# A fused transformer block in which the weights of later stages are made beside the first rows, and the hand-over between its two phases is re-dealt

## What was changed

- The first block keeps the loads, the constants and the first two row sums; the other derived weights move into the second block as functions of `later_weights`, called between the pieces of rows 0 and 1. Their buffers lie in `xe` and `xn1_t`, which the experts use later. The 14 loads of the rest of `x` move to the head of the second block's SP program.
- The first load of the stacks goes in two pieces: units 0 and 1 of 8 first, with a semaphore of their own.
- The last expert items of the second block are dealt anew: 4 fewer between the quads, 9 instead of 12 in the tail, and 7 in the first step of the third block, at chosen slots; in that step the gates come ahead of the keys. The step after it starts at the same item as before.
- The logits of the first group of queries are made in two parts: those over the first 12 of 16 key tiles at the end of the step that makes keys 2, those over the last 4 where all 16 were made.

```diff
sp.dma_start(x_sb[:, :, 1, :], x_in[1]).then_inc(t.second_x_loaded, 16)
                 for dst, src in attn_loads:
-                    sp.dma_start(dst, src).then_inc(s_attn, 16)
-                for s in range(2, S):
-                    sp.dma_start(x_sb[:, :, s, :], x_in[s]).then_inc(t.rest_x_loaded, 16)
+                    sp.dma_start(dst, src).then_inc(w.s_attn, 16)
...
-                act.wait_ge(s_pe, 3)
-                act.activation(junk[:, 0:384], pa[:, 0:384], ACT.Square, accum_out=norms[:, 0:1]).then_inc(s_act, 1)
-                act.wait_ge(s_act, 1)
-                act.activation(junk[:, 0:D], pb[:, 0:D], ACT.Square, accum_out=norms[:, 1:2]).then_inc(s_act, 1)
-
...
+                    act.dma_start(dst, src).then_inc(w.s_ffn, 16)
 
...
+def later_weights(t, m, sem):
...
+    xe = m.xe
+    w.blocks = xe[:, 0, :].rearrange("p (n h) -> p n h", h=H)
+    w.wq_t, w.bq_rep, w.wout, w.up_row = (xe[:, 1, n * P:(n + 1) * P] for n in range(4))
+    small = xe[:, 2, :]
...
+    def pe_norms(pe, pa, pb, pc):
+        pe.matmul(pa[:, 0:384], w.wu_rep[:, 0, :], t.w_qkv[:, :], start=True, stop=True).then_inc(s_norms, 1)
+        pe.matmul(pb[:, 0:D], w.wu_rep[:, 1, :], t.w_proj[:, :], start=True, stop=True).then_inc(s_norms, 1)
+        pe.matmul(pc[:, 0:2], t.ones[:, :], w.junk2[:, 0:2], start=True, stop=True).then_inc(s_norms, 1)
+
+    def pe_turn_queries(pe, pd):
+        pe.wait_ge(w.s_attn, 16 * w.attn_loads)
+        pe.transpose(pd[:, 0:P], t.w_at[:, 0:D], t.ident[:, :]).then_inc(s_turned, 1)
+
+    def pe_kink_weights(pe, pa, pb, pd):
+        pe.wait_ge(s_blocks, 3)
+        wide = w.blocks[:, :, :].rearrange("p n h -> p (n h)")
+        pe.matmul(pa[:, :], w.wq_t[:, :], wide, start=True, stop=True).then_inc(s_wide, 1)
+        pe.matmul(pb[:, :], w.bq_rep[:, :], wide, start=True, stop=True).then_inc(s_wide, 1)
+        pe.wait_ge(w.s_ffn, 16 * w.ffn_loads)
+        pe.matmul(pd[:, 224:225], w.wout[0:M2, :], w.b2_col[:, :], start=True, stop=True).then_inc(s_wide, 1)
+
+    def a_squares(act, pa, pb):
+        act.wait_ge(s_norms, 3)
+        act.activation(w.junk[:, 0:384], pa[:, 0:384], ACT.Square, accum_out=w.norms[:, 0:1]).then_inc(s_squares, 1)
+        act.wait_ge(s_squares, 1)
+        act.activation(w.junk[:, 0:D], pb[:, 0:D], ACT.Square, accum_out=w.norms[:, 1:2]).then_inc(s_squares, 1)
+
+    def p_norm_root(pool):
+        pool.wait_ge(s_ratio, 2)
+        pool.tensor_tensor(w.norms[:, 4:6], w.norms[:, 2:4], w.half[:, :], ALU.pow).then_inc(s_root, 1)
+
+    def v_scale_first(dve, pc):
+        dve.wait_ge(s_squares, 2)
+        dve.reciprocal(w.norms[:, 6:8], w.norms[:, 0:2]).then_inc(s_ratio, 1)
+        dve.wait_ge(s_ratio, 1)
+        dve.tensor_tensor(w.norms[:, 2:4], pc[:, 0:2], w.norms[:, 6:8], ALU.mult).then_inc(s_ratio, 1)
+        dve.wait_ge(s_root, 1)
+        dve.tensor_tensor(w.sigma[:, :], w.norms[:, 4:6], w.sigma[:, :], ALU.mult).then_inc(s_ratio, 1)
+        dve.wait_ge(s_ratio, 3)
+        dve.tensor_scalar(t.w_qkv[:, :], t.w_qkv[:, :], w.sigma[:, 0:1], None, ALU.mult).then_inc(w.s_scaled, 1)
+        dve.tensor_scalar(t.w_proj[:, :], t.w_proj[:, :], w.sigma[:, 1:2], None, ALU.mult).then_inc(w.s_scaled, 1)
+
+    def v_kinks(dve, pd):
+        pe_rep, kink = w.pe_rep, w.kink
+        dve.wait_ge(w.s_attn, 16 * w.attn_loads)
...
+        dve.tensor_tensor(w.blocks[:, :, :], kink[:, :].unsqueeze(2).broadcast_to([P, 2 * NPOS, H]),
+                          w.head_of[:, :].unsqueeze(1).broadcast_to([P, 2 * NPOS, H]), ALU.mult).then_inc(s_blocks, 1)
+        dve.tensor_scalar(w.bq_rep[:, :], t.ones[:, :], w.bq_col[:, 0:1], None, ALU.mult).then_inc(s_blocks, 1)
+        dve.wait_ge(s_turned, 1)
+        dve.tensor_copy(w.wq_t[:, :], pd[:, 0:P]).then_inc(s_blocks, 1)
+
+    def v_kinks_copied(dve, pa, pb):
+        dve.wait_ge(s_wide, 2)
+        dve.tensor_copy(t.w_kink[:, :], pa[:, :])
+        dve.tensor_copy(t.b_kink[:, :], pb[:, :]).then_inc(w.s_done, 1)
+
+    def v_inner_weights(dve, pd):
+        dve.wait_ge(w.s_ffn, 16 * w.ffn_loads)
+        for odd in range(2):
+            half_of = slice(M2 * odd, M2 * odd + M2)
+            by_j = lambda v: v[half_of, :].rearrange("m (k two) -> m k two", two=2)[:, :, odd]
+            dve.tensor_copy(t.s_in[half_of, :], by_j(w.w1_in))
+            dve.scalar_tensor_tensor(t.b_in[half_of, :], by_j(w.w1_in), w.bin_col[half_of, 0:1], by_j(w.b1_in),
+                                     ALU.mult, ALU.add)
+            dve.tensor_tensor(t.w_out[half_of, :, :], w.wout[half_of, :].unsqueeze(1).broadcast_to([M2, K2, D]),
+                              by_j(w.w2_in).unsqueeze(2).broadcast_to([M2, K2, D]), ALU.mult)
+        dve.wait_ge(s_wide, 3)
+        dve.tensor_tensor(t.b_out[:, :], pd[:, 224:225], w.bout_col[:, :], ALU.add).then_inc(w.s_done, 1)
+
...
-EARLY_ITEMS = 4 * E * EARLY + 20
-TAIL_ITEMS = 12
+EARLY_ITEMS = 4 * E * EARLY + 16
+TAIL_ITEMS = 9
+GATE_ITEMS = 7
+GATE_SLOTS = [0, 1, 2, 11, 13, 16, 22]
...
-            if w == 0 and s == 0:
+            if b == 0 and w == 0 and s == 0:
+                pe.wait_ge(s_first_stack, 64)
+            elif s == 0 and w == (1 if b == 0 else 0):
                 pe.wait_ge(s_stack, 64 * b + 64)
...
+        def d_rest_of_x(sp):
+            x_in = a["L0_attn_batch"].rearrange("s (c p) d -> s p c d", p=P)
+            for b in range(2, S):
+                sp.dma_start(x_t[:, :, b, :], x_in[b]).then_inc(t.rest_x_loaded, 16)
+
+        def d_load_first(sp):
+
+            await_(sp, passed["sync"], s_written["q"], 96)
+            await_(sp, passed["sync"], s_written["k"], 96)
+            for units, done in ((slice(0, 2), s_first_stack), (slice(2, PAIRS), s_stack)):
+                for k, stack in (("q", t.q_stack), ("k", t.k_stack)):
+                    src = scratch[k].rearrange("(u e) r d n -> e (r d) u n", e=2)
+                    for e in range(2):
+                        sp.dma_start(stack[64 * e:64 * e + KS, 0, units, :], src[e][:, units, :]).then_inc(done, 16)
...
                 pe.sem_inc(s_av, 4)
-                for piece in range(3):
+                w_later.pe_norms(pe, st_bank[:, 0, :], st_bank[:, 1, :], o_bank)
+                w_later.pe_turn_queries(pe, h_bank)
+                pe_project_in(pe, 0, 0, fill_no(-1, "row0_in0"))
+                pe.wait_ge(w_later.s_scaled, 2)
+                for piece in range(1, 3):
                     pe_project_in(pe, 0, piece, fill_no(-1, f"row0_in{piece}"))
                 pe_project_values(pe, fill_no(-1, "in0"))
                 pe.wait_ge(s_vext, 1)
+                w_later.pe_kink_weights(pe, st_bank[:, 0, :], st_bank[:, 1, :], h_bank)
                 for piece in range(3):
                     pe_project_in(pe, 1, piece, fill_no(-1, f"in{piece}"))
+                pe.wait_ge(w_later.s_done, 2)
                 for g in range(2 * UNITS):
                     pe_scores(pe, 0, 0, g // UNITS, g % UNITS)
                     if g == 7:
...
                 v_norm_in(dve, 0)
+                w_later.v_scale_first(dve, o_bank)
+                w_later.v_kinks(dve, h_bank)
                 v_first_part(dve, own, 0, "q", fill_no(-1, "row0_in1"))
                 v_first_part(dve, own, 0, "k", fill_no(-1, "row0_in2"))
                 dve.wait_ge(t.second_x_loaded, 16)
                 v_stats(dve, own, lambda c: x_t[:, c, 1, :], stats, mv, "in")
                 v_norm_in(dve, 1)
+                w_later.v_kinks_copied(dve, st_bank[:, 0, :], st_bank[:, 1, :])
                 v_first_part(dve, own, 1, "q", fill_no(-1, "in1"))
                 v_first_part(dve, own, 1, "k", fill_no(-1, "in2"))
+                w_later.v_inner_weights(dve, h_bank)
                 for g in range(2 * UNITS):
                     v_maxima(dve, 0, g // UNITS, g % UNITS)
                 for b in range(S):
             def _(act):
                 act.sem_inc(s_exp, 1)
...
+                w_later.a_squares(act, st_bank[:, 0, :], st_bank[:, 1, :])
                 a_copy_misc(act, xn_t[:, :], fill_no(-1, "row0_in0"))
...
+                w_later.p_norm_root(pool)
                 p_parts(pool, 0, "q", fill_no(-1, "row0_in1"))
...
+                d_rest_of_x(sp)
                 d_write(sp, 0, "q")
                 d_write(sp, 0, "k")
-                d_load(sp, 0, 0)
+                d_load_first(sp)
                 m.d_biases(sp)
+                await_(sp, passed["sync"], s_first_stack, 64)
                 await_(sp, passed["sync"], s_stack, 64)
                 d_write(sp, 1, "q")
                 d_write(sp, 1, "k")
...
-        self.slots = (ATTEND_SLOTS if attend is not None else list(range(items)))[:items]
+        self.slots = (slots or (ATTEND_SLOTS if attend is not None else list(range(items))))[:items]
...
     item = EARLY_ITEMS + TAIL_ITEMS
-    steps = [Step(item, 0, keys=0, gates=7), Step(item, 16, summed=6, keys=1, gates=8),
-             Step(item + 16, 16, keys=2)]
+    steps = [Step(item, GATE_ITEMS, late_keys=0, gates=7, slots=GATE_SLOTS)]
```

(121 more changed lines are left out.)

56 lines of the change are left out of this document (19 added, 37 removed).

## The computation

```python
x = L0_attn_batch                                   # (16, 512, 128)
x = x + ln(causal_attention_16_heads(ln(x)))        # spectral-norm weights; 16 batch rows of 512 positions
x = x + ln(moe(ln(x)))                              # 8 experts, top 2 of 8, hidden 512, y * mask, mean
x = x + ln(cope_attention(ln(x)))                   # over the 16 batch rows at each of 512 positions:
    # logits = q.k * scale;  gates = sigmoid(logits);  pos = reversed cumsum of gates
    # logits += interpolated (q @ pos_emb) at pos;  softmax;  @ v;  @ Wo
x = x + ln(per_channel_ffn(ln(x)))                  # 64 channels x 16 inner units
```

## Where the time went without the edit

| what | value |
|---|---|
| median of 3 runs | 2402.4 us (2401.48 to 2403.11) |
| profiled execution: its time, its span | 2407.32 us, 2405.6 us |
| busy share of the span: PE, DVE, ACT, POOL | 85%, 73%, 46%, 36% |
| busy in 1060 to 1080 us: PE, DVE, ACT | 17.63, 0.55, 10.27 us |
| busy in 1100 to 1120 us: PE, DVE, ACT | 10.60, 2.58, 6.17 us |
| busy in 1120 to 1140 us: PE, DVE, ACT | 9.26, 5.28, 3.61 us |
| busy in 1400 to 1500 us: PE, DVE, ACT | 88.80, 94.12, 38.38 us |
| granted TensorE clock, share of full: 1080 to 1100, 1100 to 1120, 1120 to 1140, 1140 to 1160 us | 1.00, 0.68, 0.56, 1.00 |
| first block ends, first score matmul, second block ends, first logits of the third | 31.1, 64.4, 1102.7, 1225.9 us |

### One profiled run, no edit

How to read it: one execution, slowest core, us unless ns; L and a number is a source line. 1 busy time by engine, 2 the same in 40 slices (tenths; PEclk the granted TensorE clock), 3 DMA queues, 4 the chain that set the end, 5 groups by cost and what they waited for, 6 DMA issues and landing times. The chain is left out here.

```text
span 2405.6 us, 38024 instructions
## 1 busy us (share of the span) xinstructions
PE 2048.5 (85%) x12661; PEld 1243.2 (52%) x12661; DVE 1763.1 (73%) x4613; ACT 1108.7 (46%) x1861; POOL 860.3 (36%) x1366
## 2 busy tenths in 40 slices
PE   3588999999999999996979889998899986777765
PEld 1133555555555555554756666766666763443333
DVE  3677666666666666631069999998999999999883
ACT  0344555555555555552443334443334334555552
POOL 3233444444444444332123444334343432122221
PEclk9988999999999999997989999999999998988886
DMA  5533323233333322100000000100000000000000
GB/s 135 114 77 80 77 54 81 63 72 72 72 72 72 72 67 60 37 2 36 36 8 29 36 1 36 36 18 19 1 36 36 1 1 1 14 14 9 9 14 13
DMA packets 87813, 101.21 MB, mean 42 GB/s; under 512 B 11065, under 2 KB 82369, under 8 KB 83521
## 3 DMA queue, kind: packets, MB, share of 16 engines
q1 hardware_dynamic: 80770, 94.42, 15.8%
q10 hardware_dynamic: 6848, 4.36, 0.7%
HBM read 68.35 MB, written 29.62 MB: 41 GB/s over the span
## 5 line engine op out<-in xcount | busy, mean ns | idle before, releaser
L783 DVE CUSTOM_DVE_ANT_0 scores<-scores,causal 128x512 f32<-128x512 f32 (+3 forms) x1024 | 475.3, 521 | 316.1 <-PE scores L643 314.6
L493 PEld LDWEIGHTS experts_bank<-w,hidden 128*128 128x128 f32 x4096 | 526.9, 194 | 181.7 <-issue 145.7
L493 PE MATMUL experts_bank<-w,hidden 128*128 128x128 f32 x4096 | 558.3, 281 | 11.4 <-ACT hidden L481 11.4
L984 POOL TENSOR_SCALAR_AFFINE_SELECT probs<-probs 128x256 f32<-128x256 f32 (+1 forms) x448 | 191.2, 441 | 536.1 <-ACT probs L898 532.1
L898 ACT ACTIVATE probs<-turned 128x1024 f32<-128x1024 f32 x320 | 326.4, 1020 | 81.7 <-PE turned L663 54.1
L475 PE MATMUL rest_bank<-xe,w 128*128 128x512 f32 x576 | 306.3, 619 | 56.8 <-ACT hidden L481 47.5
L481 ACT ACTIVATE hidden<-rest_bank 128x512 f32<-128x512 f32 x288 | 169.8, 594 | 368.4 <-PE rest_bank L475 207.4
L464 POOL TENSOR_TENSOR xe<-xn_t,mask_all 128x512 f32<-128x512 f32 x128 | 229.8, 1804 | 175.5 <-ACT xn_t L452 87.3
L481 ACT ACTIVATE hidden<-hidden_bank 128x512 f32<-128x512 f32 x224 | 133.5, 596 | 298.5 <-PE hidden_bank L475 166.6
L475 PE MATMUL hidden_bank<-xe,w 128*128 128x512 f32 x448 | 232.0, 600 | 0.0
L1433 PE MATMUL rest_bank<-hidden,w_out 128*128 128x512 f32 x256 | 143.7, 693 | 51.8 <-ACT hidden L1749 51.7
(11 more groups left out here) (255 smaller groups left out, 3058.9 us busy)
## 6 DMA issues: line engine op xcount, KB each, us to landing
mask_all<-mask_scratch SPq DMA_DIRECT2D x32, 1024.0 KB, 4.9
stack_q<-parts_q SPq DMA_DIRECT2D x96, 128.0 KB, 2.4
stack_k<-parts_k SPq DMA_DIRECT2D x96, 128.0 KB, 2.4
q_stack<-stack_q SPq DMA_DIRECT2D x32, 384.0 KB, 5.7
k_stack<-stack_k SPq DMA_DIRECT2D x32, 384.0 KB, 9.2
x<-in_L_attn_batch_dram SPq DMA_DIRECT2D x16, 256.0 KB, 5.1
w<-in_L_ffn_W_dram ACTq DMA_DIRECT2D x16, 256.0 KB, 3.2
out_dram<-x SPq DMA_DIRECT2D x16, 256.0 KB, 2.3
```

What stands on the lines that cost most here:

```text
L493: mm = pe.matmul(bank[:, n * P:(n + 1) * P], m.hidden[:, q % 4, n * P:(n + 1) * P], t.w2[:, k, :], start=False, stop=(k == E * F - 1), ski ...
L783: ins = dve.tensor_tensor_reduce(scores, scores, t.causal[:, N - width:N], 1.0, LOWEST, ALU.add, ALU.max, mx[:, w % 2, e, p, qt:qt + 1])
L984: pool.affine_select(out=diagonals, in_=diagonals, compare_op=ALU.is_ge, fill=0.0, base=0, pattern=[[0, heads.stop - heads.start], [1, P]] ...
```

## Forecast, written ahead of the run

The prediction took engines waiting for a chain, not throughput, as the bound at three places. Gains of 15 + 17 + 12 = 44 us gave 2358 us, between 2347 and 2371.

## Timing with the edit

Run time went down by 1.6%.

The changed kernel takes 2363.25 us (median of 4 runs, 2357.31 to 2367.2); the kernel before took 2401.94 us (median of 4, 2397.64 to 2403.11). The ratio is 0.984, with a 95% interval of 0.9815 to 0.9866: 38.7 us less, where 44 us less (2358 us) was forecast.

What follows compares the result with a forecast made beforehand.

Steps and rivals of the forecast that it cites:

- The start: Before the first score: derived weights moved beside rows 0 and 1 bring it from 64.4 to near 49 us; gain 15 us.
- The hand-over: Between second and third block: barrier about 11 us earlier, then 5 + 1 us to the first weighted rows; gain 17 us.
- TensorE kept busy: From the barrier to the first weighted rows: seven expert items there keep TensorE busy, worth 1 us of the 17.
- The first logits: Before the first logits in the third block: part of them moves into VectorE's 36.5 us wait; gain 12 us.
- three quarters of the eight operations move into that hole: First logits: of eight VectorE operations (18.3 us), 13.7 us move into the 36.5 us wait for the experts' total.
- TensorE takes back about 2 us: Steps behind the first logits: TensorE, 89% busy with fewer items done ahead, takes back about 2 us of the gain.
- The rival: Row 0: 3.7 MB of row loads ahead of stack writes delay it, experts swallow the rest; about 2410 us, slower 0.01.

## Afterwards

### Why the prediction was right, and which term was mis-sized

The main cause of the gain of 38.7 us is that two chains, before the first score and at the barrier between the second and third block, no longer leave TensorE without other work beside them. With the old start put back the kernel took 2383.88 us against 2363.54, 20.3 us more; with the old hand-over put back it took 2379.44 us, 15.9 us more. The early logits bring only 2.9 us: with all logits made at once again it took 2366.41 us. Part of the closeness to the forecast of 44 us is luck: the start brought 5 us more than forecast, which hides more than half of the 9 us by which the logits fell short.

- **The start, forecast as 15 us: right in mechanism, 20.3 us in size.** The forecast was that derived weights made beside rows 0 and 1 bring row 0's statistics 17 us forward, and that the first score then waits for the last derived weight, near 49 us. In the trace the statistics move from 31.14 to 14.28 us and the first score from 64.37 to 47.08 us, released by that weight. 17.3 us are shown there (the first score came at 46.8 to 48.6 us in six traces with the new start), and they last through all sixteen rows to the end. The remaining 3 us are within what the rows vary by from run to run.
- **The hand-over, forecast as 17 us: right, 15.9 us.** The forecast was 11 us ahead of the barrier, since seven expert items leave that stretch, and behind it 5 us for the gates ahead of the keys and 1 us for a TensorE kept busy. Ahead of the barrier, the last row itself (from the addition of row 14 to that of row 15) took 42.4 and 40.9 us in two traces of the changed kernel instead of 45.7, and from the last output row to the work behind the barrier it takes 2.1 us instead of 7.7: 8.9 to 10.4 us. Behind it, the way to the first weighted rows took 27.8 us before, 22.1 us with the gates first and no items beside them, and 21.0 us with the seven items: 5.7 and 1.1 us. The kernel with the gates first and the seven items back ahead of the barrier took 2377.84 us, 14.3 us more than with them beside the chain.
- **"TensorE kept busy", forecast as 1 us: the mechanism is shown.** With the items the granted clock stays at 1.00, the 2.4 GHz level, from the barrier to the first items of the next group of tiles, and three hidden products take 3.02 us; without them it is 0.50 to 0.59 in the same stretches, at or near the 1.2 GHz level, after waits such as one of 6.08 us, and the same three take 5.48 us. So the items cost the chain nothing, it was even 1.1 us shorter with them (21.0 against 22.1 us). The Trainium skill, TensorE: Matmul & The Clock Gate, Part 1, says that a monitor sets the array's clock to one of these two levels by how busy the array has lately been; by that rule the trace agrees.
- **The first logits, forecast as 12 us: mis-sized, 2.9 us.** The step that failed is "three quarters of the eight operations move into that hole". The 36.5 us for which VectorE waited for the experts' total were read as free from their beginning. But the logits need the queries, which TensorE makes late in that step: they were copied at 1160.9 us, 4.4 us before the experts' total was ready at 1165.3. The trace of the kernel before had the same 4.4 us between the two copies. From then on the early logits (14.3 us) held VectorE, and the total, on which the last keys and then the last logits wait, was taken 10.2 us late, at 1175.45 us. Against the kernel with all logits at once, 12.8 us less stand behind the last keys (5.8 us in place of 18.6; the forecast had 13.7), and the last keys come 10.3 us later: 2.5 us are left. Of these 2.4 went to a wait for the sigmoid, whose ScalarE instruction stands behind relus that TensorE paces, where before it was the logits that came last; 1.0 us came back in three VectorE products that took 2.3 us in place of 3.4. The trace shows 1.1 us of net gain at the first peak of the softmax, the medians 2.9; runs of one kernel lie 2.5 to 4 us apart, so the two do not contradict each other.
- **"TensorE takes back about 2 us" of it: right in size, 2.4 us, by another way.** The forecast had TensorE short of time over the later steps, since fewer items are done ahead of them. What is seen is the wait for the sigmoid above, in the first step alone; a loss over the later steps is not shown, as they vary by 6 us from trace to trace.
- **The rival, that row loads ahead of the stack writes hold up row 0: did not happen.** The writes of row 0's parts were issued at 27.54 us against 43.12 before, and what ended the wait for the first score was a derived weight.

That the loss was the collision and no limit further back was shown by a kernel in which the same early logits stand behind the statistics of the total: it took 2358.53 us, 5.0 us less than the changed kernel, and reached the first softmax peak 7.1 us sooner, counted from the last output row. After that peak it took 1129.0 us, the changed kernel 1126.6 and 1128.5 in two traces. Seen from the end: start, hand-over and logits add to 39.1 us, 38.7 were measured, closer than the intervals of the parts warrant.

Left open: how the 17.3 us shown at the first score divide between moving the derived weights and loading the stacks in two pieces (no kernel had one without the other; since the first score waited for a derived weight, the first piece ended no later than that), and the remaining 3 us of the start. An estimate for the first: in the kernel before it took 11.7 us from the issue of the stack loads (52.63 us) to the score that waited for them; from their issue at 37.05 us in the changed kernel the same would end at 48.8 us, 1.7 us behind the measured 47.1. By that the two pieces bring at most some 2 us, and the moved weights the rest.

### What to carry to other kernels

Idle time of an engine can be used only from the moment at which the inputs of the moved work are there: read when the last of them is written, not how long the engine waits, and ask what comes out of the wait first, for the moved work stands ahead of it. Work laid beside a latency-bound chain can be free and more than free on TensorE, as it also holds the clock that the chain's own products run at. Place moved work behind the first link of the chain that an engine serves, where it waits for others.

### What the runs showed of the hardware

- A GpSimd operation on 128x4 elements that takes 0.24 us took 1.54 us when it was issued 0.28 us into a VectorE product of two tensors in SBUF (1168.27 to 1170.0 us), and ended about when that did; one of 0.20 us took 1.56 us beside a later such product. Beside a VectorE reduction, which reads one tensor (1179.07 to 1180.8 us), an operation of 0.24 us took its 0.24 us. In the changed kernel a cast of 0.61 us took 1.64 us beside the VectorE product that makes `w_out` (1.21 us). The Trainium skill, SBUF — State Buffer, Who interferes with whom, says that a VectorE instruction with two SBUF inputs contends with a GpSimd instruction that reads SBUF, and that the port pair they share is locked by one at a time. By that rule the trace agrees. In the kernel with the logits behind the total about 2 us of the way to the last keys were lost to it.
- The same rows of the same program took 979.6 to 985.4 us from the first score to the addition of row 14 in six traces, a spread above the 2.9 us that one part of the change was worth. One source is seen: TensorE's wait for the transfer of the maxima rows in row 2 was up to 3.6 us in some traces and under 0.6 us in others, with either start. Such a part has to be read from the distance between two events in the trace, beside the medians.
